# Half of the head rankings moved from the opening into the first two turns, clip reads split by partitions, slots cleared in the loop, one variance product dropped

### What is the reference?

```python
# block 1: attention in which only the strongest fifth of the queries attends
q_norm = sum(q * q)                          # per head and token
top_idx = top_k(q_norm, 150)                 # 256 rankings: 32 clips x 8 heads, each of 750
q = q * mask(top_idx)                        # other queries are zero: they attend evenly
attn_out = softmax(q k^T * scale) v @ o_w + o_b
h1 = layernorm(x + attn_out)
h2 = layernorm(h1 + relu(h1 @ f1_w + f1_b) @ f2_w + f2_b)
h  = max_pool2(relu(conv3(h2 + attn_out)))   # 750 -> 375 tokens
# block 2: r = layernorm(h); then xn = r / sqrt(mean(r*r) + 1e-6) * norm_w
h += r + merge(ssm(xn), ffn(xn))             # W_in, depthwise conv, scan, gelu
# block 3: layernorm, then a switch with 16 experts and 900 places each
pos = running count of the tokens routed to the same expert
out = where(pos < capacity, expert(x), x) * route_prob
h += out
```

### Which lines change?

- The opening ranks only the first 128 rows (clips 0 to 15). The second 128 rows of norms are kept in a tile `late` and ranked on VectorE in 19 slices between the steps of turns 0 and 1; TensorE turns them, and ScalarE copies them, at the end of turn 1.
- A clip read becomes two DMAs, of partitions 0 to 111 and 112 to 124, in the opening and in the loop. Clip 0 for the layers is read in the opening.
- The clearing write becomes eight, four in turn 0 and four in turn 1.
- The constant parts of the layers' tiles are set in the opening. The first picks are made by VectorE (four of six chunks) and GpSimd (two of six).
- Block 2's scale of the centred rows comes straight from the first variance v, as (v(1 + 1e-6) + 1e-11) to the power -1/2, instead of from squares and a variance product of the normed rows; the projection's banks 6 and 7 change places. One table load of ScalarE in the loop is dropped.
- The last stretch holds 12 experts' slots in SBUF instead of 16.

```diff
                     if j >= NX:
                         sp.wait_ge(s_xt, j - NX + 1)
-                    sp.dma_start(xin[:, j % NX], x[order[j]].rearrange("(c p) d -> p c d", p=LC))\
-                      .then_inc(s_in[j % NX], 16)
+                    rows_of = x[order[j]].rearrange("(c p) d -> p c d", p=LC)
+                    for p in (slice(0, 112), slice(112, LC)):
+                        sp.dma_start(xin[p, j % NX], rows_of[p]).then_inc(s_in[j % NX], 16)
...
+                rows_of = x[0].rearrange("(c p) d -> p c d", p=LC)
+                for p in (slice(0, 112), slice(112, LC)):
+                    sp.dma_start(l_xin[p], rows_of[p]).then_inc(s_x, 16)
+                sp.wait_ge(s_p16, 1)
+                sp.dma_start(place_d[0:128, :], rank16[:, :]).then_inc(s_ps, 16)
+                sp.wait_ge(s_ps, 16)
 
             @block.gpsimd
             def _(pool):
...
                                allow_small_or_imprecise_dtypes=True))
+                for one in (l_fused, l_xp, l_run):
+                    pool.memset(one[:, :], 0.0).then_inc(s_zero, 1)
+                pool.memset(l_npart[:, :, :, :], 0.0).then_inc(s_zero, 1)
+                pool.memset(l_vx[:, :, :, HD + 1:32], 0.0).then_inc(s_zero, 1)
+                pool.memset(l_vx[:, :, :, HD:HD + 1], 1.0).then_inc(s_zero, 1)
+                made(pool.memset(l_rows[:, :, 2 * D:ROW], 0.0))
+                pool.iota(l_rows[:, :, 2 * D], pattern=[[LC, NT]], base=0, channel_multiplier=1,
+                          allow_small_or_imprecise_dtypes=True).then_inc(s_ids, 1)
+                pool.wait_ge(s_zero, 6)
...
-                    if g > 0:
-                        pe.wait_ge(s_tc, g)
-                    for c in range(NL):
-                        last = pe.transpose(ps[0:LC, c, 128 * g:128 * g + 128], rank[:, g, LC * c:LC * c + LC],
-                                            ident[:, :])
-                    last.then_inc(s_t, 1)
+                pe.wait_ge(s_k[0], 3)
+                for c in range(NL):
+                    last = pe.transpose(ps[0:LC, c // 4, 128 * (c % 4):128 * (c % 4) + 128], rank[:, LC * c:LC * c + LC],
+                                        ident[:, :])
+                last.then_inc(s_t, 1)
 
             @block.scalar
...
 
             @block.vector
             def _(dve):
-                def find(i, g):
+                def find(i):
                     if i == 0:
-                        dve.wait_ge(s_nc, g + 1)
+                        dve.wait_ge(s_nc, 1)
                     else:
...
                 if later(a):
                     sp.wait_ge(sA["x_turned"], a)
-                sp.dma_start(xin[:, :, :], x[bass.ds(a, 1)].rearrange("a (c p) d -> p (a c) d", p=LC))\
-                  .then_inc(sA["x_loaded"], 16)
+                rows_of = x[bass.ds(a, 1)].rearrange("a (c p) d -> p (a c) d", p=LC)
+                for p in (slice(0, 112), slice(112, LC)):
+                    sp.dma_start(xin[p], rows_of[p]).then_inc(sA["x_loaded"], 16)
 
             def load_places(a):
 
...
 
+            def empty_slots(first):
+
+                flat = slots_d.rearrange("(p t) w -> p t w", p=128)
+                n = E * SLOTS // 128 // 8
+                for k in range(first, first + 4):
+                    sp.dma_start(flat[:, n * k:n * k + n, :], empty[:, None, :].broadcast_to([128, n, ROW]))\
+                      .then_inc(s_empty, 16)
+
+            def store_late():
+
+                sp.wait_ge(s_p16, 2)
+                sp.dma_start(place_d[128:256, :], l_rank16[:, :]).then_inc(s_ps, 16)
+
             def turn(a, b, c, more=True):
+                if isinstance(a, int) and a == 2:
+                    sp.wait_ge(s_ps, 32)
                 if a is not None and more:
                     load_x(a + 1)
                     load_places(a + 1)
+                if isinstance(a, int) and a < 2:
+                    empty_slots(4 * a)
+                if isinstance(a, int) and a == 1:
+                    store_late()
                 if c is not None:
                     sp.wait_ge(sC["base_ready"], c + 1)
                     sp.dma_start(out[bass.ds(c, 1)].rearrange("a (c p) d -> p (a c) d", p=LC), rows[:, :, D:2 * D])\
                       .then_inc(sC["stored"], 16)
 
-            load_x(0)
             load_places(0)
             turns(turn, sp)
             sp.wait_ge(sC["stored"], 16 * B)
...
+                    else:
+                        pool.wait_ge(s_empty, 16 * 8)
                     scatter(c)
 
-            pool.memset(rows[:, :, 2 * D:ROW], 0.0).then_inc(sC["c_pool"], 1)
-            pool.wait_ge(sC["c_pool"], 1)
-            pool.iota(rows[:, :, 2 * D], pattern=[[LC, NT]], base=0, channel_multiplier=1,
-                      allow_small_or_imprecise_dtypes=True).then_inc(sC["ids_ready"], 1)
-            picks(0)
-            pool.wait_ge(s_empty, 16)
+            pool.wait_ge(sA["place_ready"], 1)
+            for c in range(4, NL):
+                for h in range(H):
+                    last = pool.tensor_scalar(pick[:, c, KTOP * h:KTOP * h + KTOP], kept_iota[0:LC, :],
+                                              place[:, c, h:h + 1], None, ALU.is_equal)
+                last.then_inc(sA["pick_ready"], 1)
             turns(turn, pool)
             pool.wait_ge(sC["scattered"], 16 * NT * B)
...
 
 
+            def turn_late(a):
+
+                if isinstance(a, int) and a == 1:
+                    pe.wait_ge(s_k[1], 3)
+                    for c in range(NL):
+                        last = pe.transpose(ps[0:LC, 6 + c // 4, 128 * (c % 4):128 * (c % 4) + 128],
+                                            l_rank[:, LC * c:LC * c + LC], ident[:, :])
+                    last.then_inc(s_t, 1)
+
             def center1(b):
                 pe.wait_ge(sA["res_ready"], b + 1)
...
             def c_variance(c, k):
-                pe.wait_ge(sC["c_squared"], 3 * c + k + 1)
-                if k == 2:
+                pe.wait_ge(sC["c_squared"], 2 * c + k + 1)
+                if k == 1:
                     pe.wait_ge(sC["hn_copied"], c + 1)
                 product(7, mean[:, :], csq[:, :], "c_var")
 
             def project(c):
                 pe.wait_ge(sC["xn_ready"], c + 1)
-                product(6, w_in[:, 0:128], xn[:, :], "xs_done")
-                product(7, w_in[:, 128:256], xn[:, :], "z_proj")
+                pe.wait_ge(sC["c_rstd"], 3 * c + 2)
+                product(7, w_in[:, 0:128], xn[:, :], "xs_done")
+                pe.wait_ge(sC["u_ready"], c + 1)
+                product(6, w_in[:, 128:256], xn[:, :], "z_proj")
 
...
 
             def c_square(c, k):
-                if k == 1:
-                    act.wait_ge(sC["u_ready"], c + 1)
-                    act.activation(csq[:, :], u[:, :], ACT.Square).then_inc(sC["c_squared"], 1)
-                else:
-                    act.wait_ge(sC["c_center"], 2 * c + 1 + k // 2)
-                    act.activation(csq[:, :], ps[:, 6, 0:T], ACT.Square).then_inc(sC["c_squared"], 1)
-
-            def c_deviation(c, k, steps):
-                act.wait_ge(sC["c_var"], 3 * c + k + 1)
-                act.activation(csq[:, :], ps[:, 7, 0:T], ACT.Ln, bias=(eps6 if k == 1 else eps5)[:, 0:1])\
+                act.wait_ge(sC["c_center"], 2 * c + k + 1)
+                act.activation(csq[:, :], ps[:, 6, 0:T], ACT.Square).then_inc(sC["c_squared"], 1)
+
+            def block_scale(c, steps):
+
+                act.wait_ge(sC["c_var"], 2 * c + 1)
+                act.activation(xn[:, :], ps[:, 7, 0:T], ACT.Ln, bias=eps11[:, 0:1], scale=1.0 + 1e-6)\
                    .then_inc(sC["c_act"], 1)
                 act.wait_ge(sC["c_act"], steps.next())
+                act.activation(xn[:, :], xn[:, :], ACT.Exp, scale=-0.5).then_inc(sC["c_rstd"], 1)
+
+            def c_deviation(c, k, steps):
+                act.wait_ge(sC["c_var"], 2 * c + k + 1)
+                act.activation(csq[:, :], ps[:, 7, 0:T], ACT.Ln, bias=eps5[:, 0:1]).then_inc(sC["c_act"], 1)
+                act.wait_ge(sC["c_act"], steps.next())
                 act.activation(csq[:, :], csq[:, :], ACT.Exp, scale=-0.5).then_inc(sC["c_rstd"], 1)
...
                 if C: c_deviation(c, 0, csteps)
                 if Bb: squares(b, 1)
-                if C: c_square(c, 1)
-                if C: c_deviation(c, 1, csteps)
                 if Bb: deviation(b, 1, bsteps)
                 if C: filter_in(c)
...
@@ -1227,16 +1291,15 @@
                 if A: copy_max_rows(a)
                 if C: decays(c)
                 if A: exps(a, 0)
-                act.preload_act_table_set("natural_log_exp_and_others")
                 if C: copy_scaled(c)
                 if A: exps(a, 1)
                 if A: exps(a, 2)
                 if Bb: deviation(b, 2, bsteps)
                 if A: exps(a, 3)
                 if C: copy_hn(c)
...
 
 
+            def find(i):
+                if i > 0:
+                    dve.wait_ge(s_r[1], i)
```

(131 more changed lines are left out.)

113 lines of the change are left out of this document (62 added, 51 removed).

### Where does the old version spend its time?

One profiled execution on the slowest core, in us unless ns is written; L12 is line 12 of the kernel. 1 busy time (PEld: TensorE's weight loads), 2 busy tenths in 40 slices (PEclk: granted clock), 3 DMA queues, 4 the chain that ended last, 5 costly groups with the idle time before them and its releaser, 6 DMA issues. The chain is left out here.

```text
span 2884.0 us, 46674 instructions
## 1 busy us (share of the span) xinstructions
PE 2387.9 (83%) x16840; PEld 1351.9 (47%) x16840; DVE 1674.9 (58%) x3340; ACT 1315.1 (46%) x1913; POOL 1566.8 (54%) x1874
## 2 busy tenths in 40 slices
PE   6635899989999999999999999999999999986452
PEld 3322455555555555555555555555555555543341
DVE  0552366666666666666666666666666666664111
ACT  3311355555555554555555555555555555553110
POOL 1017456666666666566665666656656656400377
PEclk9865899999999999999999999999999999996655
DMA  3490111111111111111111111111111111100550
GB/s 98 124 242 9 31 31 40 38 38 38 38 38 38 38 38 38 37 37 37 37 36 36 36 36 35 35 34 34 34 34 34 34 34 34 29 5 4 136 128 12
DMA packets 138275, 134.90 MB, mean 47 GB/s; under 512 B 15842, under 2 KB 133014, under 8 KB 136311
## 3 DMA queue, kind: packets, MB, share of 16 engines
q1 hardware_dynamic: 121846, 123.42, 16.4%
q0 software_dynamic: 16384, 10.90, 1.6%
HBM read 100.91 MB, written 42.85 MB: 50 GB/s over the span
## 5 line engine op out<-in xcount | busy, mean ns | idle before, releaser
L674 POOL TENSOR_SCALAR pick<-kept_iota,place 125x150 f32<-125x150 f32 x1536 | 1273.1, 847 | 73.6 <-PE ps L774 53.6
L704 POOL DMA_INDIRECT slots<-rows,slot x96 | 116.8, 1217 | 918.9 <-DVE slot L1577 820.4
L1300 DVE TENSOR_REDUCE nmax<-ps 100x4 f32<-100x1500 f32 x192 | 329.5, 1716 | 67.9 <-PE ps L789 64.3
L1083 ACT ACTIVATE probt<-ps 125x1200 f32<-125x1200 f32 x192 | 224.8, 1171 | 98.4 <-PE ps L812 94.0
L875 PE MATMUL ps<-cen,f1w 128*128 128x375 f32 x512 | 218.4, 554 | 31.4 <-ACT ff L1115 21.1
L809 PE MATMUL ps<-bq,kt 32*125 32x300 f32 x1536 | 175.2, 530 | 42.1 <-ACT probt L1083 24.7
L1115 ACT ACTIVATE ff<-ps,vec 128x750 f32<-128x750 f32 x128 | 113.4, 886 | 176.0 <-PE ps L875 172.4
L789 PE MATMUL ps<-kt,bq 32*100 32x375 f32 x1536 | 176.6, 530 | 15.3 <-DVE nmax L1300 11.4
L884 PE MATMUL ps<-ff,f2c 128*128 128x375 f32 x512 | 171.7, 477 | 0.0
L875 PEld LDWEIGHTS ps<-cen,f1w 128*128 128x128 f32 x512 | 100.6, 211 | 142.4 <-ACT ff L1115 61.3
L1725 POOL DMA_INDIRECT out<-done,ids x128 | 127.6, 997 | 58.6 <-issue 35.6
(11 more groups left out here) (286 smaller groups left out, 4663.1 us busy)
## 6 DMA issues: line engine op xcount, KB each, us to landing
spread<-place_scratch SPq DMA_DIRECT2D x64, 585.9 KB
spread<-place_scratch SPq DMA_DIRECT2D x64, 293.0 KB
slots<-empty SPq DMA_DIRECT2D x1, 15600.0 KB, 64.9
held<-slots SPq DMA_DIRECT2D x16, 975.0 KB
p_xin<-in_x SPq DMA_DIRECT2D x32, 375.0 KB
xin<-in_x SPq DMA_DIRECT2D x32, 375.0 KB
out<-rows SPq DMA_DIRECT2D x32, 187.5 KB
out<-done,ids POOLq DMA_INDIRECT x128, 2.3
```

What stands on the lines that cost most here:

```text
L674: last = pool.tensor_scalar(pick[:, c, KTOP * h:KTOP * h + KTOP], kept_iota[0:LC, :], place[:, c, h:h + 1], None, ALU.is_equal)
L704: pool.indirect_dma_start(out=slots_d[:, :], out_offset=bass.IndirectOffsetOnAxis(ap=slot[:, k:k + 1], axis=0), in_=rows[:, k, :], in_offs ...
L1083: act.activation(probt[:, c, :, :], ps[0:LC, 0:NP, 0:PQ], ACT.Exp).then_inc(sA["prob_ready"], 1)
L1300: dve.tensor_reduce(nmax[:, n, m, :], ps[0:QC, 0:NP, 0:LH], AX.X, ALU.max, negate=True)\
```

### How fast was the old version?

| what | value |
|---|---|
| median of 3 runs | 2883.42 us (2883.32 to 2885.07) |
| the profiled execution, its span | 2885.77 us, 2884.0 us |
| PE, DVE, ACT, POOL busy | 83%, 58%, 46%, 54% |
| PE busy by slices of 72.1 us, first six, tenths | 6 6 3 5 8 9 |
| PE busy, slices 7 to 36 | 9 in each |
| GB/s, first five slices | 98 124 242 9 31 |
| clearing write (slots<-empty) | 15,600 KB, 64.9 us from issue to landing |
| clip reads of the opening (p_xin<-in_x) | 32 of 375 KB |

### What happened to the run time?

New time over old: 0.9509, so faster.

| | kernel before | changed kernel |
|---|---|---|
| median | 2883.37 us | 2741.56 us (2738.18 to 2743.14, 4 runs) |
| ratio to before | | 0.9509 (95% interval 0.9493 to 0.9526) |
| span of the profiled execution | 2884.0 us | 2738.8 us |
| PE, DVE, ACT, POOL busy | 83, 58, 46, 54% | 85, 61, 46, 57% |

What follows compares the result with a forecast made beforehand. Clip reads were taken to pace the opening, TensorE the loop and indirect stores the final stretch. The terms 43 + 37 + 12 - 10 + 33 = 115 us gave about 2770 us, 8 in 10 between 2738 and 2812.

Steps and rivals of the forecast that it cites:

- The term of the clip pace: Opening: with split reads TensorE sets about 3.2 us a clip; last head sums near 105 us, 43 us less.
- the first picks: First turn: picks take 14 us instead of 30.7 us with VectorE sharing; 12 us off the first gather.
- the table load: ScalarE in the loop: dropping the 1.28 us load is partly felt, within the 1.1 us saved a turn.
- the end: Final stretch: paced by indirect stores, so it stays as it was.
- From the ranks to the first turn: After the weights: one ranking, clearing moved, clip preloaded; opening ends about 3 us behind the first transposes, 37 us saved.
- The cost of the late ranking: First two turns: 19 slices of about 1.9 us, mostly in VectorE's waits; 10 us given back.
- The loop: Loop turns: one variance product of 0.89 us and a table load go; 1.1 us a turn, 33 us in all.
- The strongest way to the other side: Opening and first turns: clips don't speed up, late ranking and clearing delay steps; about 2895 us; slower given 0.02.

### Why the prediction held, and where its terms were off

The prediction was 2770 us, and 2741.56 us was measured: inside its range of 2738 to 2812, though only 4 us above its lower end, with 142 us saved where 115 were forecast. Its main mechanism held: clip reads paced the opening, and the ranking and the clearing held the first turn. The term of the clip pace was sized too small, the first picks and the table load were priced too high, and the end was put at nothing.

**The main cause.** The opening gave 104 of the 145 us between the two traces: the first turn starts at 106.0 us instead of 209.9 us. The largest part, 65.3 us, comes from the way a clip is read. As one DMA of 125 partitions, reads moved 95 GB/s at a DMA share of 0.36, and TensorE waited for clips; as 112 and 13 partitions, they moved 227 GB/s at a share of 1.07. The split done alone in the kernel before made it 64 us faster (ratio 0.9779, 0.9763 to 0.9795). Cutting at 115 instead of 112, which leaves two reads of nearly the same sizes, lost 53 us of the changed kernel's gain, at a share of 0.40 and 113 GB/s. So the number of partitions that a read names decided its speed, and not the number of reads.

**The pace of the clips, the term that was mis-sized.** The prediction gave TensorE 3.2 us a clip after the split, from no row, and put the last head sums at 105 us, 43 us earlier. They end at 84.8 us, 65.3 us earlier, which is 2.65 us a clip on average (84.8 us over 32 clips). In the kernel before, TensorE is busy for 97.7 us up to the end of the head sums, 3.05 us a clip, at a mean granted clock of 0.86; in the changed kernel it is busy for 77.2 us, 2.41 us a clip, at 1.00. So 3.2 us is near what a clip costs at the lower clock. At 1.00 a clip takes 0.8 us of transposes and 1.4 us of queries, and every four clips 1.5 us of head sums. Waits for clips didn't always go with a lower clock: with the cut at 115, TensorE was busy 20.0 of 30 us at a clock of 1.00 and waited for most clips, and only in the 25 us behind that was the clock 0.86. (The 4.7 us a clip that the prediction put for the kernel before is the mean of the whole opening; at 95 GB/s a clip of 375 KB takes 4.0 us.) This term alone is 22 of the 30 us by which the saving between the traces, 145.2 us, exceeds the forecast.

**From the ranks to the first turn.** Forecast 37 us, measured 38.6 us. Three waits went together: the second ranking (22.2 us of TensorE's idle time), the rank store behind the clearing, and the first clip's load. They ran side by side, so their prices don't add up. From the first rank transposes to the first turn it takes 2.4 us in the changed kernel, 36.0 us with only the second ranking put back in the opening, 28.7 us with only the clearing put back, and 39.8 us with both where they were (the kernel before with the split reads alone). Either alone would have hidden most of what removing the other brings. Putting the ranking back cost 20 us in all, and the clearing 29 us.

**The first picks.** Forecast 12 us off the first gather by sharing the picks between VectorE and GpSimd; from the first turn's start to the end of the first gather it was 27.5 us and is 20.2 us, 7.3 us less. The gather is the group of products that takes the picked queries. The prediction looked at the picks (the comparisons that mark the kept queries) as its only feed, beside its own earlier work. But VectorE makes 32 of them, 7.4 us, ahead of the clip's mean and of `xc`, the centred clip, and TensorE now waits 4.1 us for `xc`.

**The cost of the late ranking.** Forecast 10 us for the slices of the second ranking in the first two turns, and measured at 10.1 us over turns 0 and 1 by putting the ranking back in the opening, or 11.8 us with turn 2. Of the 3.4 us in turn 0, TensorE's longer waits for VectorE make nearly all: for the row maxima 10.2 instead of 9.2 us, and for the parts made from them (`npart`) 5.6 instead of 3.4 us. In turn 1 (73.4 against 66.7 us) the waits are a small part, 2.1 us more for `cen`, the rows that go into block 1's feed-forward products, which VectorE makes behind the last slice. There 4.7 us are longer matmuls, with a granted clock of 0.84 instead of 0.90. Why the clock is lower there is not shown.

**The loop.** Forecast 33 us, from a product of 0.89 us and part of a table load of 1.28 us. Measured 35.0 us over turns 3 to 30, but by another sum, so that the near agreement is luck in part. With the table load put back the kernel was at a ratio of 0.9533 (0.9517 to 0.9548), against 0.9509 (0.9493 to 0.9526) without it. Its turns 4 to 30 took 1962.8 us; the same loop without the load took 1958.9 to 1963.2 us in four kernels, and TensorE's wait for the exponentials was the same. So the load's part was nil or near it. With a spare product put in, a turn grew by 0.77 us of the 1.27 us saved, or by 0.62 of 1.12 us against the slowest of those four traces. Part of that is an effect which the prediction didn't have: the granted clock dips in fewer turns. Long turns, of about 74 us at a mean clock of mostly 0.93, were 17 of 27 before, 7 or 8 after, and 13 with the spare product. A long turn takes 1.6 to 1.9 us more than a short one, so by an estimate from these numbers ten fewer of them are 0.6 to 0.7 us a turn, about half of the gain. Why a turn dips is not shown. What the part of the gain that the product doesn't explain comes from (0.5 us a turn) was not separated; the swapped banks of the projection and the shorter chain to it are what is left.

**The end.** Forecast nothing, measured 7.1 us between the two traces. Three other kernels that run the changed kernel's loop and end as they are (with the reads cut at 115, with the ranking back or the clearing back in the opening) took 378.4 to 378.8 us from turn 31 to the end, where the changed kernel took 375.7 and the kernel before 382.8. So about 4 us are the change's, and 3 us are the scatter of the traces: the first 76 us ran at a mean clock of 1.00 in the changed kernel's trace, and at 0.96 in those of the three. The part that all of them show lies in the last turn, where no attention covers the chain of blocks 2 and 3. Before the change the normed rows waited there for a variance of their own. TensorE's timeline of the last turn, before the change and then after it:

```profile
2640.22 0.90 PE L899 MATMUL ps<-csq,mean 128*128 128x375 f32 x2 [0.57 <-ACT csq L1131]
2643.46 1.62 PE L899 MATMUL ps<-csq,mean 128*128 128x375 f32 x2 [2.34 <-ACT csq L1128]
2646.93 2.87 PE L899 MATMUL ps<-xn,w_in 128*128 128x375 f32 x4 [1.85 <-DVE xn L1392]
```

```profile
2497.86 0.90 PE L949 MATMUL ps<-csq,mean 128*128 128x375 f32 x2 [0.57 <-ACT csq L1189]
2501.06 2.84 PE L949 MATMUL ps<-xn,w_in 128*128 128x375 f32 x4 [2.31 <-ACT csq L1203]
```

From the first variance to the projection it took 6.7 us, and takes 3.2 us. A spare product put back there, with nothing else of the chain, makes it 4.6 us. So the chain of square, variance product, logarithm, exponential and multiplication was worth 3.5 us where nothing else fills TensorE, and the product alone 1.4 us of that. The last stretch, of the experts, is paced by indirect stores as forecast and didn't change, with 12 experts' slots held instead of 16: the last 193 us have POOL busy for 130.1 us before and 130.3 us after. The strongest way to the other side, clips that don't speed up, would have needed the split to do nothing, and the split alone gave 64 us.

### What carries over to other kernels?

When the DMA share is a third and an engine still waits for loads, look at how many partitions a transfer names, and cut it so that the larger part is a multiple of sixteen partitions: here 112 and 13 instead of 125 gave 227 GB/s instead of 95, and 115 and 10 only 113. Before pricing a wait, ask what else ends at the same place: the ranking, the store behind the clearing and the first load hid one another, and only together were they worth 38.6 us. Price an engine's work in a stretch that becomes dense by its durations at the full clock (2.4 us of TensorE a clip here, and not 3.05). Where nothing covers a chain, price it by its whole length, 6.7 us before and 3.2 us after, and not by its product. And before a few us are put down to an edit, look at how much the same code scatters between traces: 27 turns of one loop took 1958.9 to 1963.2 us.

### What did the runs show of the hardware?

- Clips of 375 KB (125 partitions x 6 x 128 values) were read at 95 GB/s and a DMA share of 0.36 as one DMA, at 113 GB/s and 0.40 as 115 and 10 partitions, and at 227 GB/s and 1.07 as 112 and 13. The cuts at 115 and at 112 differ by 50.4 us over 32 clips.
- A store of 187.5 KB landed 2.1 us after its issue, and 16.3 us after it behind eight clearing writes on the same queue, 15,600 KB in all, which moved 266 GB/s. The writes ahead of it also delayed its issue from 94.7 to 115.5 us, and TensorE stood idle for 27.75 us before the first turn.
- TensorE's granted clock was 1.00 while it was busy 29.5 of 30 us in the opening, and 0.85 while it was busy 21.0 of 30 us; but it was also 1.00 while it was busy 20.0 of 30 us, with the reads cut at 115. In the loop the mean over a turn is 0.93 to 0.98, and the turns at 0.93 take 1 to 2 us more than those at 0.98. Among kernels with the same loop 7 or 8 of 27 turns were long, and 13 with one product more in a turn. The Trainium skill, "TensorE: Matmul & The Clock Gate", section "Part 1: The HAM clock gate (the "warmup" mystery)", says that the gate's default is the throttled state and that activity releases it. The trace agrees at the idle end: with the clearing back in the opening TensorE was busy 0.7 of 26 us, and its granted clock was 0.52, nearly all of it at the lower level of 1.2 GHz.
- A table load of 1.28 us on ScalarE that stands ahead of a wait for TensorE cost nothing measurable: 27 turns took 1962.8 us with it, and 1958.9 to 1963.2 us without it. The Trainium skill, "ScalarE: Activation LUTs", section "What ACT_TABLE_LOAD costs", gives about 1283 ns for the load, and the trace agrees with 1283 ns.
